# Ternary feed-forward: raw weights landed and summed during the opening stage, signs made tile by tile, and one normalisation moved

### What is the reference?

```python
def ternary_quant(w):
    s = jnp.mean(jnp.abs(w))
    q = jnp.clip(jnp.round(w / s), -1.0, 1.0) * s
    return w + jax.lax.stop_gradient(q - w)
w1q, w3q, w2q = ternary_quant(w1), ternary_quant(w3), ternary_quant(w2)
h1 = jnp.einsum('bsd,hd->bsh', x, w1q)
h3 = jnp.einsum('bsd,hd->bsh', x, w3q)
g = jax.nn.silu(h1) * h3
return jnp.einsum('bsh,dh->bsd', g, w2q)
...
x = _layernorm(x + _L0_xattn_ref(x, ctx_1024, mask_BxS2_bf1, ...), axis=-1)
x = _layernorm(x + _L0_ffn_ref(x, L0_ffn_w1, L0_ffn_w3, L0_ffn_w2), axis=-1)
```

### What does the change do?

- The three raw weights get places of their own. The first still lands in the free buffer; the second and third now land while the opening stage runs out, over its buffers whose last readers are done, and lie beside the places where the signs go.
- ScalarE sums magnitudes inside the opening stage: one chunk of the first weight in each of 11 late steps, six chunks of the second in two steps of the tail, and the other 16 chunks behind its last work there. One TensorE sum over the partitions serves all three weights.
- The signs are made tile by tile in the first batch of the ternary loop: ScalarE writes `Sign(w + half)`, VectorE one pass `min(w > half, Sign(w + half))` for each of the three weights.
- The last batch's second normalisation leaves the opening stage and is done on VectorE in the second batch of the ternary loop.
- The loads of the next stage's weights wait until all signs are made.

The diff, cut:

```diff
+class Ternary:
+    CHUNK, FT = 512, 11
...
+    def load_rest(self, sp):
+        sp.dma_start(self.raw3[:, :, :], self.of[1]).then_inc(self.full[1], 16)
+        sp.dma_start(self.raw2a[:, :, :], self.of[2][:, 0:6, :]).then_inc(self.full[2], 16)
+        sp.dma_start(self.raw2b[:, :, :], self.of[2][:, 6:self.FT, :]).then_inc(self.full[2], 16)
...
+    def sum_chunk(self, act, n, c):
+        at = n * self.chunks + c
+        if c == 0:
+            act.wait_ge(self.full[n], 32 if n == 2 else 16)
+        if at >= 2:
+            act.wait_ge(self.absed, at - 1)
+        act.activation(self.junk[:, at % 2, :], self.chunk(n, c), ACT.Abs,
+                       accum_out=self.part[:, n, c:c + 1]).then_inc(self.absed, 1)
@@ opening stage, queue of loads @@
-                    load_ahead(sp)
+                    tern.load_first(sp)
+            sp.wait_ge(c_lo, UNITS)
+            sp.wait_ge(a_full, a_at["v", UNITS - 1, 0] + 1)
+            sp.wait_ge(q_full, HEADS // 2)
+            tern.load_rest(sp)
@@ opening stage, ScalarE @@
+        sums_at = {HEADS - 16 + c: [(0, c)] for c in range(tern.chunks)}
+        sums_at[HEADS + 1], sums_at[HEADS + 2] = [(1, c) for c in range(4)], [(1, c) for c in (4, 5)]
+        sums_behind = [(1, c) for c in range(6, tern.chunks)] + [(2, c) for c in range(tern.chunks)]
...
+                for n, c in sums_at.get(i, ()):
+                    tern.sum_chunk(act, n, c)
+            for n, c in sums_behind:
+                tern.sum_chunk(act, n, c)
@@ opening stage, VectorE @@
-                    if u >= UNITS - B and part_of < LN_PARTS:
+                    if UNITS - B <= u < UNITS - 1 and part_of < LN_PARTS:
@@ ternary stage, loads @@
+            sp.wait_ge(up_in, FT)
+            sp.wait_ge(down_in, FT)
             for weight in ahead:
                 weight.load(sp)
@@ ternary stage, TensorE @@
+                if b == B - 1:
+                    pe.wait_ge(late_steps, LN_STEPS)
...
+                    if b == 0:
+                        pe.wait_ge(up_in, f + 1)
...
+                    if b == 0:
+                        pe.wait_ge(down_in, f + 1)
...
             x_over(0)
+            pe.wait_ge(mag_ready, 1)
+            pe.matmul(m_ps[:, 0:3], core.ones[:, :], mag[:, :], start=True, stop=True).then_inc(mag_full, 1)
@@ ternary stage, ScalarE @@
-            for n, (of, _, _) in enumerate(flat):
-                act.wait_ge(raw_full[n], 16)
-                for c in range(N * P // MC):
-                    ab = act.activation(junk[:, :], of[:, c * MC:(c + 1) * MC], ACT.Abs, accum_out=part[:, n, c:c + 1])
...
+            def signs_of_ups(f):
+                cols = slice(f * P, (f + 1) * P)
+                act.activation(t1[:, :, cols], tern.raw1[:, :, cols], ACT.Sign, bias=half[:, 0, 0:1])
+                if f >= SIGNS:
+                    act.wait_ge(up_in, f - SIGNS + 1)
+                act.activation(sign3[:, f % SIGNS, :, :], tern.raw3[:, :, cols], ACT.Sign, bias=half[:, 0, 1:2]).then_inc(signs_up, 1)
+            def signs_of_downs(f):
+                act.activation(t2[:, f, :], tern.row(f), ACT.Sign, bias=half[:, 0, 2:3]).then_inc(signs_down, 1)
...
                     act.activation(u[:, f % 2, :], h_ps[:, f % 2, 0:S], ACT.Silu, scale=scale[:, 0:1]).then_inc(u_full, 1)
+                    if b == 0:
+                        if f + 3 < FT:
+                            signs_of_ups(f + 3)
+                        if f + 1 < FT:
+                            signs_of_downs(f + 1)
...
             x_high(0)
+            act.wait_ge(scaled, 1)
+            signs_of_ups(0)
+            signs_of_ups(1)
+            signs_of_downs(0)
+            signs_of_ups(2)
@@ ternary stage, VectorE @@
-                dve.tensor_scalar(flat_to, of[:, :], half[:, 1, n:n + 1], None, ALU.is_lt).then_inc(prep, 1)
-                dve.wait_ge(prep, n + 1)
-                dve.scalar_tensor_tensor(out=flat_to, in0=of[:, :], scalar=half[:, 0, n:n + 1],
-                                         in1=flat_to.bitcast(F32), op0=ALU.is_gt, op1=ALU.subtract).then_inc(tern, 1)
+            dve.wait_ge(tern.absed, 3 * tern.chunks)
+            dve.tensor_reduce(mag[:, :], tern.part[:, :, 0:tern.chunks], AX_X, ALU.add).then_inc(mag_ready, 1)
+            def ups(f):
+                cols = slice(f * P, (f + 1) * P)
+                dve.wait_ge(signs_up, f + 1)
+                dve.scalar_tensor_tensor(out=t1[:, :, cols], in0=tern.raw1[:, :, cols], scalar=half[:, 0, 0:1],
+                                         in1=t1[:, :, cols].bitcast(F32), op0=ALU.is_gt, op1=ALU.min)
+                dve.scalar_tensor_tensor(out=t3[:, :, cols], in0=tern.raw3[:, :, cols], scalar=half[:, 0, 1:2],
+                                         in1=sign3[:, f % SIGNS, :, :], op0=ALU.is_gt, op1=ALU.min).then_inc(up_in, 1)
+            def downs(f):
+                dve.wait_ge(signs_down, f + 1)
+                dve.scalar_tensor_tensor(out=t2[:, f, :], in0=tern.row(f), scalar=half[:, 0, 2:3],
+                                         in1=t2[:, f, :].bitcast(F32), op0=ALU.is_gt, op1=ALU.min).then_inc(down_in, 1)
+            def late_rows(part):
+                rows = core.x[:, (B - 1) * QT:B * QT, :]
...
+                normalise_part(core, late, dve, part, rows, lambda q: rows[:, q, :], w)
...
                 for f in range(FT):
                     if has(b, "prev") and f <= LN_PARTS:
                         finish(b - 1, f)
+                    if b == 1 and LN_PARTS < f <= 2 * LN_PARTS:
+                        late_rows(f - LN_PARTS - 1)
...
+                    if b == 0:
+                        if f + 2 < FT:
+                            ups(f + 2)
+                        downs(f)
...
             x_low(0)
+            dve.wait_ge(mag_full, 1)
+            dve.tensor_scalar(scale[:, :], m_ps[:, 0:3], 1.0 / count, None, ALU.mult)
+            dve.tensor_scalar(half[:, 0, :], m_ps[:, 0:3], 0.5 / count, None, ALU.mult).then_inc(scaled, 1)
+            dve.wait_ge(scaled, 1)
+            ups(0)
+            ups(1)
```

More of the change, by code:

```diff
@@ L181, in wait, with __init__, place, load_first @@
         eng.wait_ge(self.full, 16)
+class Ternary:
+    CHUNK, FT = 512, 11
+    def __init__(self, nc, ctx, w1, w3, w2, first_home):
+        self.nc, self.of = nc, (w1, w3, w2)
+        n = DK * self.FT * P
+        self.chunks = n // self.CHUNK
+        self.raw1 = first_home[:, 0:n].rearrange("p (k n) -> p k n", k=DK)
+        self.junk = ctx.enter_context(nc.sbuf_tensor("tern_junk", [P, 2, self.CHUNK], BF16))
+        self.part = ctx.enter_context(nc.sbuf_tensor("tern_part", [P, 3, 16], F32))
+        self.full = [ctx.enter_context(nc.semaphore(f"tern_full{n}")) for n in range(3)]
+        self.absed = ctx.enter_context(nc.semaphore("tern_absed"))
+    def place(self, at3, at2a, at2b):
+        self.at3 = at3
+        self.raw3 = self.nc.alloc_sbuf_tensor_at("tern_raw3", [P, DK, self.FT * P], F32, offset=at3)
+        self.raw2a = self.nc.alloc_sbuf_tensor_at("tern_raw2a", [P, 6, D], F32, offset=at2a)
+        self.raw2b = self.nc.alloc_sbuf_tensor_at("tern_raw2b", [P, self.FT - 6, D], F32, offset=at2b)
+    def load_first(self, sp):
+        sp.dma_start(self.raw1, self.of[0]).then_inc(self.full[0], 16)
+    def load_rest(self, sp):
+        sp.dma_start(self.raw3[:, :, :], self.of[1]).then_inc(self.full[1], 16)
+        sp.dma_start(self.raw2a[:, :, :], self.of[2][:, 0:6, :]).then_inc(self.full[2], 16)
+        sp.dma_start(self.raw2b[:, :, :], self.of[2][:, 6:self.FT, :]).then_inc(self.full[2], 16)
+    def row(self, f):
+        return self.raw2a[:, f, :] if f < 6 else self.raw2b[:, f - 6, :]
+    def chunk(self, n, c):
+        if n == 2:
+            return self.row(c)
+        flat = (self.raw1 if n == 0 else self.raw3[:, :, :]).rearrange("p k n -> p (k n)")
+        return flat[:, c * self.CHUNK:(c + 1) * self.CHUNK]
+    def sum_chunk(self, act, n, c):
[6 more added lines that the diff above has]
+                       accum_out=self.part[:, n, c:c + 1]).then_inc(self.absed, 1)
 class Room:
@@ L202, in norm_tiles, with opening_stage @@
                 "nt": self.sb("nt", [P, QT])}
-def opening_stage(core, wv, wo, bv, bo, x_in, xwq, xwk, xwv, xwo, ctx_T, mask_rows, kept, landing, load_ahead):
+def opening_stage(core, wv, wo, bv, bo, x_in, xwq, xwk, xwv, xwo, ctx_T, mask_rows, kept, landing, tern, home3):
     nc = core.nc
@@ L221, in opening_stage @@
         some = m.sb("some", [P, B])
+        at_wh = nc.sbuf_base
         wh = m.sb("wh", [P, PARTS * 512], F32R)
+        at_wl = nc.sbuf_base
         wl = m.sb("wl", [P, PARTS * 512], F32R)
+        at_c = nc.sbuf_base
         c_in = m.sb("c_in", [P, CK, S])
@@ L227, in opening_stage @@
         xT = m.sb("xT", [P, 2, 2, DK, S], F32R)
+        assert at_c <= home3 and home3 + 4 * DK * tern.FT * P <= nc.sbuf_base
+        tern.place(home3, at_wh, at_wl)
         kT = m.sb("kT", [P, 2, 2, 2, S], F32R)
@@ L818, in _, with ternary_ffn_stage @@
```

(67 more changed lines are left out.)

### What does the profiler show before the change?

The page is one execution under the profiler, slowest core; times in us unless marked ns, Lnnn a source line. Parts: engine busy times, 40 slices in busy tenths (PEclk is TensorE's granted clock), DMA queues, the critical chain, the costliest instruction groups (busy, mean ns, idle before and its releaser), DMA issues. The chain is left out here.

```text
span 2793.5 us, 40584 instructions
## 1 busy us (share of the span) xinstructions
PE 2419.5 (87%) x14706; PEld 1886.5 (68%) x14722; DVE 1732.2 (62%) x5047; ACT 1233.2 (44%) x2998; POOL 292.4 (10%) x773
## 2 busy tenths in 40 slices
PE   5879999999992899989999999999598888886597
PEld 3668999999882899757766766676365555553354
DVE  6655767667786566544554454455366666666797
ACT  2434544545444121143543453444265555554675
POOL 3221000000000000000000000000121111110244
PEclk8999999999996999999999999999799999998799
DMA  4101211211103200000000000000100000001200
GB/s 162 61 23 38 73 35 35 79 36 58 53 9 122 106 1 1 2 1 1 1 1 1 1 1 1 1 1 1 53 5 5 5 5 5 5 5 56 88 27 31
DMA packets 41445, 83.29 MB, mean 30 GB/s; under 512 B 4768, under 2 KB 18080, under 8 KB 40096
## 3 DMA queue, kind: packets, MB, share of 16 engines
q1 hardware_dynamic: 41248, 80.70, 8.2%
HBM read 72.30 MB, written 8.39 MB: 29 GB/s over the span
## 5 line engine op out<-in xcount | busy, mean ns | idle before, releaser
L1941 DVE TENSOR_REDUCE s_nmax<-s_a_ps 128x2 f32<-128x512 f32 x256 | 172.3, 683 | 170.2 <-PE s_a_ps L1733 166.5
L651 ACT ACTIVATE s_p<-s_ms,s_nmax 128x256 f32<-128x256 f32 x256 | 128.5, 503 | 192.3 <-DVE s_nmax L754 192.3
L754 DVE CUSTOM_DVE_ANT_0 s_ms<-s_s_ps,s_bias 128x256 f32<-128x256 f32 x256 | 98.2, 422 | 176.2 <-PE s_s_ps L529 175.7
L1351 ACT ACTIVATE l_wo_w<-l_wo_w,s_nmax 128x128 f32<-128x128 f32 (+1 forms) x256 | 114.4, 447 | 197.7 <-DVE s_nmax L1446 196.9
L512 PE MATMUL s_q_ps<-s_xT,s_wh 128*128 128x256 f32 x1024 | 190.0, 286 | 0.0
L1194 PE MATMUL s_s_ps<-l_wqb_w,s_lT 128*128 128x512 f32 x384 | 175.7, 597 | 16.0 <-DVE l_wo_w L1416 15.3
L904 PE MATMUL s_h_ps<-s_xh,s_t 128*128 128x256 f32 x704 | 173.6, 285 | 8.7 <-DVE s_xl L989 8.7
L1838 ACT ACTIVATE s_pT<-s_s_ps 128x512 f32<-128x512 f32 x256 | 151.8, 607 | 49.4 <-PE s_s_ps L1746 47.1
L562 PE MATMUL s_y_ps<-s_wh,s_oT 128*128 128x512 f32 x512 | 173.5, 400 | 0.0
L904 PE MATMUL s_h_ps<-s_xl,s_t 128*128 128x256 f32 x704 | 173.1, 284 | 0.0
L1733 PE MATMUL s_a_ps<-s_kTz,s_qTx 128*128 128x256 f32 x512 | 138.6, 354 | 39.1 <-DVE s_nmax L1941 37.9
(11 more groups left out here) (297 smaller groups left out, 6497.6 us busy)
## 6 DMA issues: line engine op xcount, KB each, us to landing
s_x_raw<-kept SPq DMA_DIRECT2D x24, 512.0 KB, 3.3
s_c_in<-in_ctx_T SPq DMA_DIRECT2D x32, 256.0 KB, 2.7
l_wqb_w<-in_l_xwq SPq DMA_DIRECT2D x4, 1024.0 KB, 7.5
l_wqb_w<-in_l_xwo SPq DMA_DIRECT2D x4, 1024.0 KB, 10.3
kept<-s_x_raw SPq DMA_DIRECT2D x8, 512.0 KB, 2.7
l_wo_w<-in_l_wo SPq DMA_DIRECT2D x1, 4096.0 KB, 15.0
s_raw<-in_l_w1T SPq DMA_DIRECT2D x2, 2048.0 KB, 10.4
s_raw<-in_l_w2T SPq DMA_DIRECT2D x2, 2048.0 KB, 22.1
```

The source lines that it names most:

```text
L651: act.activation(p[:, h % PR, q, :], ms[:, h % 2, q, :], ACT.Exp, scale=-1.0, bias=nmax[:, h % PR, q:q + 1], accum_out=den[:, h % PR, q:q ...
L754: dve.tensor_tensor_reduce(ms[:, h % 2, q, :], s_ps[:, h % 2, q * S:(q + 1) * S], bias[:, h // PER % B, :], -SCALE, 3.0e38, ALU.add, ALU.m ...
L1351: act.activation(p[:, h % PR, q, 0:(q + 1) * P], ms[:, h % 2, q, 0:(q + 1) * P], ACT.Exp, scale=-1.0, bias=nmax[:, h % PR, q:q + 1], accum ...
L1941: dve.tensor_reduce(nmax[:, g % 2, :, 2 * pair + e], a_ps[:, n % 2, :].rearrange("p (q k) -> p q k", q=QT), AX_X, ALU.max, negate=True).th ...
```

### What were the times without the change?

| | us |
|---|---|
| median of 3 runs (2794.95 to 2799.09) | 2796.77 |
| the profiled execution: its own time | 2795.32 |
| the profiled execution: its span | 2793.5 |
| TensorE busy in the span | 2419.5 (87%) |
| VectorE busy in the span | 1732.2 (62%) |
| ScalarE busy in the span | 1233.2 (44%) |

### What was predicted before the run?

It took TensorE to be starved before its first ternary matmul and VectorE to bound the first batch. Saving 42 - 4 - 1.5 - 1 = 35.5 us gave 2761 us, 8 times in 10 between 2753 and 2771.

### Faster or slower?

Run time went down by 1.5%.

The change makes the kernel faster: 2754.27 us (2752.89 to 2761.36, 4 runs) against 2795.86 us for the kernel before on the same chip, a ratio of 0.9854 with a 95% interval of 0.9835 to 0.9874. The profiled execution's span is 2751.1 us.

What follows compares the result with a forecast made beforehand.

Steps and rivals of the forecast that it cites:

- TensorE was starved there: Between the opening stage's last projection and the first ternary matmul, TensorE waits 57.0 us for sums, transfers and whole-tensor signs.
- The start near 874 us, 42 us sooner: TensorE's first ternary matmul would start near 874 us instead of 916.37, 42 us sooner.
- the reckoned 866.2: End in us of ScalarE's 16 sums behind the opening stage, at 0.75 each after the last cast at 854.23.
- The estimate for the rest of the way, 7.5 us: From ScalarE's last sum to TensorE's start: turn, transposes, halves, mean, scale, first tile's signs and weights, 7.5 us.
- The 4 us given back in the first batch: VectorE bounds the ternary loop's first batch: 0.32 x 9 = 3 us lost, plus 1 in starting up.
- 3.15 had been reckoned: VectorE's time per tile in the first batch, 1.27 us of work plus three 512-column passes, against a pace of 2.83.
- The 1 to 2 us for the moved normalisation: Normalisation in the second batch, with 1.56 us idle per tile, may stall TensorE by 1 to 2 us.
- The 1 us for sums inside the opening stage: Eleven sums inside the opening stage, whose TensorE is nearly always busy, may cost 1 us.
- The way to the other side: Table reloads (28 us), early sums (8) and tail sums (4.5) give about 2800 us; slower by over 0.2%: chance 0.02.
- The predicted saving of 35.5 us: Whole kernel: 42 us gained before the first ternary matmul, less 4, 1.5 and 1 us of costs.

### Why was the prediction right?

The main cause of the outcome, shown by traces and runs: the hole, the time between the end of TensorE's last projection of the opening stage and its first ternary matmul, fell from 57.0 to 11.6 us, because the two later weights' transfers, most of the sums of magnitudes and most of the signs no longer stand in it. Only 4.0 us of that came back, in the first batch of the ternary loop. The kernel went from 2795.86 to 2754.27 us.

- **That TensorE was starved there, and that the work in front of its first ternary matmul is what sets the time, was right.** With the signs alone made whole before the loop again, the hole grew by 25.6 us and the first batch shrank by 3.8, and the kernel took 2780.16 us (0.9938 of the kernel before on that chip). With the second and third weight loaded and summed in the ternary stage again, the hole grew by 18.1 us and the kernel took 2776.42 us (0.9926). These are the two large parts: by the profiles 21.8 us and 18.1 us of the 41.6, each about half. Parts needn't add up in general, since work that is put back can run beside other work that is put back; here they nearly do.
- **The start near 874 us, 42 us sooner, was 3.6 us too late**: TensorE started at 870.39. The mis-sized term is ScalarE's sums. The prediction took 0.75 us for each, from a kernel in which each sum waits for the one before; the new ones wait for the one two before and took 0.61. That the wait makes the difference is read from the two kernels; no run changes it alone. With the last opening cast 0.5 us earlier they ended at 863.51 and not at the reckoned 866.2. The estimate for the rest of the way, 7.5 us, measured 870.39 - 863.51 = 6.9.
- **The 4 us given back in the first batch were right**, and so was the mechanism: 41.10 us against 37.12, with VectorE at 3.17 us per tile and no idle time where 3.15 had been reckoned. That these agree so closely is partly luck: product, cast and difference took 1.18 us and not 1.27, the three passes 1.99 and not the 1.88 that were left for them.
- **The 1 to 2 us for the moved normalisation were wrong: it costs nothing.** The second batch takes 32.23 us with it and 32.23 without it. VectorE has 4.1 us more to do there than in the kernel before, but TensorE stays busy for the whole stretch, and 11 us before the third batch's first product VectorE waits for ScalarE again as it does in an ordinary batch. The prediction set the normalisation against the idle time of single tiles; the idle time of the whole batch is what pays for it.
- **The 1 us for sums inside the opening stage was not seen.** With all 33 sums put behind the stage's work the hole grew by 10.4 us, which is 17 sums of 0.61, and the kernel took 2766.56 us (0.9907 of the kernel before). The opening stage gave nothing back: the same stretch between two of ScalarE's casts took 109.57 us with the 17 sums in it and 109.56 without.
- **The way to the other side did not come about.** It had Sign and Silu reload ScalarE's table twice per tile. The trace has one load of 1.28 us before the first Silu and none while the two alternate. The Trainium skill, "ScalarE: Activation LUTs", section "Table sets: the hidden batching unit", says that cheap functions are part of every table set, and doesn't list Sign among its examples. This trace shows that Sign needs no load beside Silu.

The predicted saving of 35.5 us was thus 6 us short of the measured 41.6, and all its costs erred to the same side: the hole lost 45.4 us where 42 had been put down, and 1.5 us for the normalisation and 1 us for the early sums did not come.

The small part with a place in the change's name is the moved normalisation. Put back alone, the hole grew by 1.7 us and the time of 2756.16 us can't be told from the change; moved alone in the kernel before, it took 5.4 us off the hole and the kernel to 2790.08 us, a ratio of 0.9977 (0.9968 to 0.9986). In the kernel before, VectorE's normalisation ended the opening stage; after the change ScalarE's sums do. They end 3.4 us later than VectorE and so cover most of the normalisation's 4.9 us.

### What carries over to other kernels?

When the matrix engine waits in front of a loop, list what must be done before its first instruction, and move all else: the transfers and reductions into the tail of the stage before, the rest tile by tile into the first round. Do so even when the first round is then bound by another engine: here 33 passes on VectorE slowed the first batch by 4.0 us, where whole passes before the loop cost 25.6. Price a moved chain of small instructions against the idle time of the whole round, and look again at which engine ends last after each move, since that sets what the next one is worth.

### What did the runs show of the hardware?

- ScalarE's sum of 128x512 absolute values costs 0.75 us when each waits for the one before, and 0.61 us when it waits for the one two before (two kernels that differ in more than this wait); the instruction itself shows 0.62 to 0.63 us and its accumulator read 0.19 in both.
- A float32 pass of VectorE with two tensor inputs (`scalar_tensor_tensor`), cut into 512 columns, takes 0.75 us by its record but follows its predecessor after 0.66. Eleven of them are 7.3 us, against 6.08 for one pass over all 5632 columns.
- The end of the opening stage's last projection moves between executions of the same code, by up to 6 us here. In the stretch from 100 to 200 us the granted clock was 1.00 in the profile of the changed kernel and 0.91 in that of the kernel with whole signs, whose opening code is the same. What sets this was not followed.
